# A DLRM forward pass on eight cores: two magnitude instructions for a table instead of four, another gather plan, another start

### What is the reference?

```python
x = _mlp(dense_x, bot, sigmoid_last=False)               # 13 -> 512 -> 256 -> 64
pooled = jax.vmap(lambda tab, ix: jnp.take(tab, ix, axis=0).sum(axis=1))(tables, indices)
                                                         # 26 tables of 12500 x 64, 20 lookups for a sample
Tcat = jnp.concatenate([x[:, None, :], jnp.transpose(pooled, (1, 0, 2))], axis=1)
Z = jnp.einsum('bim,bjm->bij', Tcat, Tcat)               # products of all pairs of the 27 vectors
R = jnp.concatenate([x, Z[:, li, lj]], axis=1)           # li, lj: below the diagonal
return _mlp(R, top, sigmoid_last=True)                   # 415 -> 512 -> 256 -> 1
```

### What was edited?

Four things change together. From table 3 on, ScalarE takes the magnitudes of a table in two instructions, of chunks 0 and 1 (56 rows) after unit 1 and of chunks 2 and 3 (42 rows) after unit 5; before, it took one for each chunk, after units 0, 2, 4 and 6. The gathers of a bag are paced by a number of units that is the same for all bags (23 or 24), and a bag is summed in the first period whose unit 2 comes at least four units after the last of them; before, bags had two or three whole periods. VectorE takes the maximum of chunk 1 of table 1 as well as of table 0, and the steps that lead to the scale of table 1 stand one unit earlier. The zero stores move from between the loads of table 2 to between those of table 3, in six pieces, without the half of `newest` that is always overwritten, and the copy of the dense vector into `slots` moves from period 0 to period 2.

```diff
-FIRST_BAG = 2
+BAG_SUM_SLOT = 2
+GATHER_FROM = 10
+LANDING_UNITS = 4
 PACE = 2
...
-def bag_period(C, bags, n):
-
-    return FIRST_BAG + (C - 1 - FIRST_BAG) * n // (bags - 1)
+def gather_unit(C, units, bags, bag):
+
+    until = units * C + BAG_SUM_SLOT - LANDING_UNITS
+    return GATHER_FROM + (until - GATHER_FROM) * bag // bags
+
+
+def bag_period(C, units, bags, n):
+
+    landed = gather_unit(C, units, bags, n + 1) + LANDING_UNITS
+    return -(-(landed - BAG_SUM_SLOT) // units) - 1
...
-        second_hi_slot = {5: 0, 6: 1, 8: 2}
+        second_hi_slot = {4: 0, 6: 1, 8: 2}
...
-        abs_slot = {0: 0, 2: 1, 4: 2, 6: 3}
-        MAX_PIECE = 1
+        ABS_PAIRS, PAIRED_FROM = ((0, 1), (2, 3)), 3
+        abs_slot = {1: 0, 5: 1}
+        MAX_PIECE, MAX_TABLES = 1, 2
...
-        early_slot = {ROWMAX_SLOT: 3, SPREAD_SLOT: 4, TOP_SLOT: 5, EXP_SLOT: 5, SCALE_SLOT: 5}
+        early_slot = {ROWMAX_SLOT: 2, SPREAD_SLOT: 3, TOP_SLOT: 4, EXP_SLOT: 4, SCALE_SLOT: 4}
...
                 for q in range(NP):
                     load_chunk(2, q)
-                    if q == 1:
-                        for whole in (slots[:, :, :].rearrange("p s k -> p (s k)"),
-                                      newest[:, :, :, :, :].rearrange("p h s k i -> p (h s k i)")):
...
+                for q in range(NP):
+                    load_chunk(3, q)
+                    zero(slot_blocks[:, q * blocks:(q + 1) * blocks, :])
+                    if q < TILES:
+                        zero(newest[q * D:(q + 1) * D, TILES - 1 - q, :, :, :].rearrange(
+                            "p s k i -> p (s k i)").rearrange("p (a x) -> p a x", x=BANK))
...
-                    first = PERIOD_OF[n - 1] if n > 0 else 0
-                    periods = PERIOD_OF[n] - first
+                    first, end = gather_unit(C, UNITS, BAGS, n), gather_unit(C, UNITS, BAGS, n + 1)
...
-                            pool.wait_ge(unpacked, UNITS * (first + 1) + UNITS * periods * l // L + 1)
+                            pool.wait_ge(unpacked, first + (end - first) * l // L)
...
+                def sum_abs_pair(t, i):
+                    q0, q1 = ABS_PAIRS[i]
+                    act.wait_ge(bound_act, abs_done(t, i))
+                    act.wait_ge(chunk_loaded[t % 2][q0], 16 * (t // 2 + 1))
+                    own = slice(FIRST_ROW[q0], FIRST_ROW[q1 + 1])
+                    nc.scalar.activation(absolute[:, 0:own.stop - own.start, :], raws[t % 2][:, own, :], ACT.Abs,
+                                         accum_out=bound[:, t, NP - 1 - i:NP - i])._wait_ge(
+                        chunk_loaded[t % 2][q1], 16 * (t // 2 + 1)).then_inc(bound_act, 1)
...
                         if t > 0 and t + 2 < C and u in abs_slot:
-                            sum_abs(t + 2, abs_slot[u])
-                        if t == 0 and u == UNITS - 1:
+                            sum_abs_pair(t + 2, abs_slot[u])
+                        if t == DENSE_PERIOD and u == DENSE_SLOT:
                             slot_dense()
...
+                    if q == MAX_PIECE:
+                        max_piece(1)
```

More of the change, by code:

```diff
@@ L55, in group_shapes, with slot_order @@
     return HS, groups, units, span
-def bag_period(C, bags, n):
-    return FIRST_BAG + (C - 1 - FIRST_BAG) * n // (bags - 1)
-def slot_order(C, G, tiles):
+def gather_unit(C, units, bags, bag):
[4 more added lines that the diff above has]
+    return -(-(landed - BAG_SUM_SLOT) // units) - 1
+def slot_order(C, G, tiles, units):
     order = [None]
-    finished_in = {bag_period(C, tiles * G, tiles * (g + 1) - 1): g for g in range(G)}
+    finished_in = {bag_period(C, units, tiles * G, tiles * (g + 1) - 1) - 1: g for g in range(G)}
     for p in range(1, C + 1):
@@ L115, in build_program @@
     M1, M2 = NTOP[1] // P, NTOP[2] // P
-    order = slot_order(C, G, TILES)
-    PERIOD_OF = [bag_period(C, BAGS, n) for n in range(BAGS)]
+    order = slot_order(C, G, TILES, UNITS)
+    PERIOD_OF = [bag_period(C, UNITS, BAGS, n) for n in range(BAGS)]
     bag_in = {p: n for n, p in enumerate(PERIOD_OF)}
@@ L221, in build_program @@
         weighted_s = sb(ctx, "weighted_s", [P, ALL_SUBS, HS, LANES], BF16)
-        absolute = sb(ctx, "absolute", [P, max(PIECES), D], BF16)
+        absolute = sb(ctx, "absolute", [P, max(PIECES[0] + PIECES[1], PIECES[2] + PIECES[3]), D], BF16)
         bound = sb(ctx, "bound", [P, C, NP + 2])
@@ L286, in build_program @@
         bot_needs = [0] * K1 + [K1] * K2 + [K1 + K2]
-        bottom_after = {1: (0,), 2: (1,), 4: (2, 3), 6: (4,), 7: (5,), 8: (6,)}
-        assert sum(bottom_after.values(), ()) == tuple(range(len(bot_steps))) and max(bottom_after) < UNITS
+        bottom_after = {1: (0,), 2: (1,), 4: (2, 3), 5: (4,), 6: (5,), 8: (6,)}
+        relu_after = {1: (0,), 2: (1,), 3: (2, 3), 5: (4,), 6: (5,), 8: (6,)}
+        for plan in (bottom_after, relu_after):
+            assert sum(plan.values(), ()) == tuple(range(len(bot_steps))) and max(plan) < UNITS
         summed_slot = [-(-FIRST_ROW[q + 1] // ROWS_PER_UNIT) - 1 for q in range(NP)]
@@ L305, in build_program @@
         FIRST_PAIRS = (ONEHOT_LEAD + 1) // 2
-        abs_slot = {0: 0, 2: 1, 4: 2, 6: 3}
-        MAX_PIECE = 1
+        ABS_PAIRS, PAIRED_FROM = ((0, 1), (2, 3)), 3
+        abs_slot = {1: 0, 5: 1}
+        MAX_PIECE, MAX_TABLES = 1, 2
         head_abs_after = {3: 2, 4: 3}
         HEAD_SPREAD_AFTER = 5
-        first_abs_slot = {0: (1, 1), 1: (1, 2), 2: (1, 3), 3: (2, 0), 4: (2, 1), 5: (2, 2), 6: (2, 3)}
+        first_abs_slot = {0: (1, 2), 1: (1, 3), 3: (2, 0), 4: (2, 1), 5: (2, 2), 6: (2, 3)}
+        DENSE_PERIOD, DENSE_SLOT = 2, 5
         ROWMAX_SLOT, SPREAD_SLOT, TOP_SLOT, EXP_SLOT, SCALE_SLOT = 7, UNITS, UNITS + 1, UNITS + 1, UNITS + 2
-        early_slot = {ROWMAX_SLOT: 3, SPREAD_SLOT: 4, TOP_SLOT: 5, EXP_SLOT: 5, SCALE_SLOT: 5}
+        early_slot = {ROWMAX_SLOT: 2, SPREAD_SLOT: 3, TOP_SLOT: 4, EXP_SLOT: 4, SCALE_SLOT: 4}
         def bound_table(step, t, u):
@@ L325, in build_program @@
         LO_TAKE_SLOT, POOL_SLOT = 1, 4
-        BAG_SUM_SLOT, BAG_TURN_SLOT, BAG_SLOT_SLOT = 2, 5, 7
+        BAG_TURN_SLOT, BAG_SLOT_SLOT = 5, 7
         SET_SLOT = 8
-        assert len(abs_slot) == NP
+        assert len(abs_slot) == len(ABS_PAIRS) and MAX_TABLES < PAIRED_FROM and len(ABS_PAIRS) <= NP
         def abs_done(t, q):
-            return NP * t + q - (1 if NP * t + q > MAX_PIECE else 0)
+            if t >= PAIRED_FROM:
+                return abs_done(PAIRED_FROM - 1, NP) + len(ABS_PAIRS) * (t - PAIRED_FROM) + q
+            return NP * t + q - sum(NP * t + q > NP * own + MAX_PIECE for own in range(MAX_TABLES))
         def bags_before(p):
@@ L412, in _, with zero @@
                     load_chunk(2, q)
-                    if q == 1:
-                        for whole in (slots[:, :, :].rearrange("p s k -> p (s k)"),
-                                      newest[:, :, :, :, :].rearrange("p h s k i -> p (h s k i)")):
[L416 to L420, removed]
+                def zero(dst):
+                    sp.dma_start(dst, zeros[0:dst.shape[0], :].rearrange("p (a x) -> p a x", a=1).to_broadcast(
+                        [dst.shape[0], dst.shape[1], BANK])).then_inc(slots_zeroed, 16)
+                slot_blocks = slots[:, :, :].rearrange("p s k -> p (s k)").rearrange("p (a x) -> p a x", x=BANK)
+                blocks = P * QUAD // BANK // NP
+                sp.wait_ge(zeros_made, 1)
+                for q in range(NP):
[4 more added lines that the diff above has]
+                            "p s k i -> p (s k i)").rearrange("p (a x) -> p a x", x=BANK))
+                for t in range(4, C):
                     for q in range(NP):
@@ L601, in _ @@
                     count_unit(0, u)
+                    for i in bottom_after.get(u, ()):
+                        bottom(i)
                     if u == HEAD_SPREAD_AFTER:
                         spread_max(0)
-                    for i in bottom_after.get(u, ()):
-                        bottom(i)
                 pe.wait_ge(bot_act, len(bot_steps))
@@ L731, in slot_dense @@
                 def slot_dense():
-                    act.wait_ge(slots_zeroed, 32)
+                    act.wait_ge(slots_zeroed, 16 * (NP + TILES))
                     act.wait_ge(bot_act, len(bot_steps))
@@ L741, in _ @@
                     unpack_unit(0, u)
+                    for i in relu_after.get(u, ()):
+                        bottom_relu(i)
                     if u in head_abs_after:
                         sum_abs(0, head_abs_after[u])
-                    for i in bottom_after.get(u, ()):
-                        bottom_relu(i)
                 for q in range(HI_BEFORE):
@@ L849, in onehot_pair, with max_piece @@
                     tt(onehot_c[:, n % RINGP, 0:s1 - s0, :, :, :], cols, mask, ALU.mult).then_inc(onehots_ready, 1)
-                def max_piece():
-                    nc.vector.tensor_reduce(bound[:, 0, MAX_PIECE:MAX_PIECE + 1], raws[0][:, chunk(MAX_PIECE), :], AX.XY,
```

(18 more changed lines are left out.)

### What does the profiler show before the change?

One profiled execution on the slowest core, in us unless ns is written; L12 is line 12 of the kernel. 1 busy time (PEld: TensorE's weight loads), 2 busy tenths in 40 slices (PEclk: granted clock), 3 DMA queues, 4 the chain that ended last, 5 costly groups with the idle time before them and its releaser, 6 DMA issues.

```text
span 507.6 us, 12102 instructions; the slowest of 8 cores (501.4 to 507.6 us)
## 1 busy us (share of the span) xinstructions
PE 426.7 (84%) x4604; PEld 326.6 (64%) x4604; DVE 438.9 (86%) x651; ACT 427.6 (84%) x631; POOL 315.4 (62%) x175
## 2 busy tenths in 40 slices
PE   0688597799698999797989878988998988889797
PEld 0455365487576778575768556776677856567595
DVE  6797597799599999999999959999999999999122
ACT  3778798589679999998999988899999999984135
POOL 3017688888657577667878877665476546876000
PEclk9998799799889999999999989999899999999899
DMA  7889676465647646546657645665565663616000
GB/s 194 258 234 380 202 203 183 105 182 139 163 122 217 173 138 207 181 136 206 190 153 196 168 120 168 178 192 163 187 195 156 193 182 108 185 12 198 4 1 1
DMA packets 34789, 83.40 MB, mean 164 GB/s; under 512 B 20766, under 2 KB 20895, under 8 KB 34604
## 3 DMA queue, kind: packets, MB, share of 16 engines
q1 hardware_dynamic: 15276, 77.38, 45.8%
q0 software_dynamic: 19456, 5.25, 10.6%
HBM read 79.47 MB, written 0.00 MB: 157 GB/s over the span
## 4 chain that ended last, share of the span: by engine, by line
ACT 27%; DVE 23%; DMA 21%; issue 20%; PE 5%; POOL 3%; SPq 0%; DVEq 0%; POOLq 0%; ACTq 0%
ACT absolute L669 12%; DMA rows<-table,look 11%; ACT counts L660 10%; DVE parts L895 7%; DMA raw_first<-counted 7%; DVE onehot_p L841 4%; DMA raw_last<-counted 4%; DVE parts L886 4%; DVE onehot_c L849 3%; ACT feats L376 3%; POOL rows L449 3%; PE ps L511 2%; PE ps L572 2%; DVE feats L376 1%; DVE newest L909 1%
## 5 line engine op out<-in xcount | busy, mean ns | idle before, releaser
L449 POOL DMA_INDIRECT rows<-table,look x160 | 311.5, 1947 | 153.2 <-issue 74.2
L511 PE MATMUL ps<-counts,parts 128*128 128x256 fp8e3 x2156 | 291.1, 284 | 0.2 <-ACT counts L660 0.2
L660 ACT CAST counts<-ps 128x990 int32<-128x990 f32 (+1 forms) x198 | 218.0, 1135 | 18.5 <-PE ps L497 17.6
L511 PEld LDWEIGHTS ps<-counts,parts 128*128 128x128 f16 x2156 | 199.3, 99 | 53.1 <-ACT counts L660 0.4
L497 PE MATMUL ps<-onehot_c,onehot_p 60*128 60x99 bf16 x1892 | 82.1, 214 | 47.6 <-ACT counts L660 26.6
L497 PEld LDWEIGHTS ps<-onehot_c,onehot_p 60*128 60x128 bf16 x1892 | 51.9, 97 | 84.2 <-ACT counts L660 47.9
L841 DVE TENSOR_TENSOR onehot_p<-iota_by_lane,place 128x1280 bf16<-128x1280 bf16 (+1 forms) x110 | 81.3, 739 | 0.7
L895 DVE SCALAR_TENSOR_TENSOR parts<-raw_first,coef,parts 128x1792 f16<-128x1792 f32 (+1 forms) x44 | 81.3, 1847 | 0.5
L895 DVE SCALAR_TENSOR_TENSOR parts<-raw_last,coef,parts 128x1792 f16<-128x1792 f32 (+1 forms) x44 | 81.2, 1847 | 0.5
L669 ACT ACTIVATE absolute<-raw_first 128x1792 bf16<-128x1792 f32 (+1 forms) x43 | 64.8, 1506 | 16.4 <-DMA raw_first<-counted 16.1
L669 ACT ACTIVATE absolute<-raw_last 128x1792 bf16<-128x1792 f32 (+1 forms) x44 | 66.5, 1511 | 6.1 <-DMA raw_last<-counted 5.9
(11 more groups left out here) (61 smaller groups left out, 186.3 us busy)
## 6 DMA issues: line engine op xcount, KB each, us to landing
raw_first<-counted SPq DMA_DIRECT2D x33, 896.0 KB, 5.9
raw_last<-counted SPq DMA_DIRECT2D x33, 896.0 KB, 5.4
raw_first<-counted SPq DMA_DIRECT2D x11, 448.0 KB, 4.8
raw_last<-counted SPq DMA_DIRECT2D x11, 448.0 KB
rows<-table,look POOLq DMA_INDIRECT x160, 5.4
slots<-zeros SPq DMA_DIRECT2D x1, 2048.0 KB, 13.0
wt<-w_top SPq DMA_DIRECT2D x1, 1792.0 KB, 9.7
newest<-zeros SPq DMA_DIRECT2D x1, 1024.0 KB, 15.7
```

The costliest lines, as they stand in the source:

```text
L449: nc.gpsimd.indirect_dma_start(rows[:, n % RING, l % SUMS, :], None, tables[n // TILES], bass.IndirectOffsetOnAxis(ap=look[:, n, l:l + 1]. ...
L511: mm = nc.tensor.matmul(acc[t % 2][:, 0:B], parts[:, j, :], count_bytes[t % 2][:, j % COLS, 0:B, j // COLS], start=(j == 0), stop=(j == SP ...
L660: nc.scalar.copy(counts[t % 2][:, :, u * UG * GS:(u * UG + g) * GS].rearrange("p c (g h s) -> p h g c s", h=HALVES, s=HS), unit_ps[n % 2][ ...
```

### What were the times without the change?

| | before |
|---|---|
| median of 3 runs | 505.26 us |
| the profiled execution, its own time | 509.32 us |
| its slowest core, span from first to last instruction | 507.6 us (the eight: 501.4 to 507.6) |
| VectorE busy | 438.9 us, 86% |
| ScalarE busy | 427.6 us, 84% |
| TensorE matmul busy | 426.7 us, 84% |
| GpSimd busy | 315.4 us, 62% |
| granted TensorE clock, mean of a core | 0.963 to 0.976 |
| median from issue to landing, a chunk of 28 rows (896 KB) | 5.9 and 5.4 us (two buffers) |
| zero store of `slots`, 2048 KB, and of `newest`, 1024 KB | 13.0 and 15.7 us |

### What did the forecast say?

The prediction took VectorE to set the pace between 75 and 430 us, idle there almost only before the bag sums. It summed 505.3 - 18 (gathers) - 6 (start) + 11 (pairs) = 492.3 us, with a range of 482 to 504 us.

### What happened to the run time?

Run time stayed within half a per cent, down by 0.4%.

The change takes next to nothing off: 504.68 us (median of 20 runs, 502.08 to 507.16) against 506.49 us of the kernel before (20 runs in the same jobs), a ratio of 0.996 with a 95% interval of 0.994 to 0.9979. A ratio here is the time of a kernel over that of the kernel before. The prediction was 492 us.

The account below looks back on a forecast made before the run.

Parts of the forecast that it names:

- VectorE's 19.6 us of waits before the bag sums: VectorE, 75 to 430 us: four waits for gathers; the even plan removes 18 us, all off the end.
- the new start: At the start: moved zero stores and a maximum taken over by VectorE cut its waits for magnitudes; 6 us less.
- the third: ScalarE, paired magnitudes from table 3 on: a longer chain makes it fall behind, giving back 0.6 us in 18 periods, 11 us.
- ScalarE's wait for chunk 1: ScalarE already waited 1.37 us for chunk 1; the pair needing it stands a unit earlier, with nothing unpacked during the wait.
- its strongest way to the other side: ScalarE, held some 5 us at the pair, starves TensorE: 2.1 us in 18 periods, 38 us, 519 us; slower by over 1%: 0.11.
- a pair saves ScalarE time: ScalarE's magnitude instructions: fixed part some 0.2 us each, so pairing saves 0.5 us for a table.

### Why was the prediction wrong?

It forecast 492 us; 504.68 us was measured, outside its range of 482 to 504. It summed three terms, -18, -6 and +11 us; the runs give about -16, -3.5 and +17.5.

- That VectorE's 19.6 us of waits before the bag sums come off the end, 18 us of them, held. With the even gather plan alone the kernel took 0.9682 of the time before, 16 us less, and no bag sum waited. Two details of the reasoning did not fit: three of the four waits were of bags with two periods, but the fourth, 3.2 us, was of the last bag, which has three; and by the code that bag's gathers may start at the same unit in both plans, and only the last of them comes three units earlier.
- That the new start gives 6 us was too high. The kernel with the gather plan and the new start was 2.3 us faster by the medians, 3.5 us by the ratios, than the kernel with the gather plan alone, both with four magnitude instructions. VectorE's waits for the maxima of tables 1 and 2, 2.5 and 5.5 us before, were none and 2.3 us after, so about 6 us of waiting did go. Against it stands the maximum of chunk 1 that VectorE took over, 2.0 us, which the sum put at nothing.
- **The step that failed is the third: that the pairs, two magnitude instructions for a table instead of four, give back 0.6 us in each of 18 periods, 11 us.** They give back 17.5 us, 0.9 us in each of the 19 periods that have them (38 such instructions). With the magnitudes in four instructions and all else as after, the kernel took 488.86 us (0.9613), and the pairs alone made the kernel before 15 us slower (1.0295). This is the main cause of the measured outcome: what the gathers gained, the pairs cost.
- Its reason was off too. It was argued mainly from ScalarE's wait for chunk 1; that wait is 8.6 us in the middle of the run against 8.5 before, and where each pair was cut in two at its place it was nil on the slowest core and the time stood at 506.93 us all the same. What grew is what ScalarE leaves undone meanwhile. Two pieces in a row take 3.3 us of ScalarE, with no counting bank emptied; TensorE, with banks for two units, waited 36.2 us for unpacks in the middle of the run, not 16.6, and up to 4.3 us at once. Then ScalarE waited 17.2 us for TensorE (3.4 with the four instructions back), and VectorE 11.6 us for maxima that came late (3.9). Over the whole span VectorE waited 42.5 us, not 29.3. The prediction had this as its strongest way to the other side, TensorE running dry in every period, at 38 us, and left it out of its sum. It is the right mechanism at about half its price.
- What shows it: with the pairs cut in two but left in their places the time stayed at 506.93 us (1.0022); with the same four instructions after units 1, 2, 4 and 5, so that an unpack stands between any two, it was 486.55 us (0.9612). So it isn't the instruction's size, and not the place of the first or the last piece, but the stretch without an unpack. With the second pair one unit sooner it was 497.88 us (0.9841) and no maximum came late in the middle of the run: 6 us come from where that pair stands, while TensorE's wait stays at 35.1 us. How the rest of the 17.5 us divides between the way over the maxima and other ways was not separated.
- Part of the way leads over the clock. On one core TensorE stood 3.90 us; during this pause its granted clock fell from 1.00 to 0.50, the 1.2 GHz level, and eleven matmuls took 2.53 us behind it, not 1.43. The cores' mean clock was 0.963 to 0.976 before, 0.949 to 0.972 after, and 0.979 to 0.986 with the four instructions after units 1, 2, 4 and 5. How much of the 17.5 us is the clock's and how much the standing still was not separated. The Trainium skill, in "TensorE: Matmul & The Clock Gate", section "What's actually happening", says that the default state is throttled and activity releases the throttle; the trace agrees, with 0.50 from 166 us on, in a pause that began at 162.5 us, and 1.00 from 173 us, behind some 6 us of matmuls.
- That a pair saves ScalarE time held, 0.6 us for a table where 0.5 was forecast (the fixed part of an instruction, put at 0.2 us, is nearer 0.3 by the durations it was taken from, 0.99 and 1.70 us): the two take 3.3 and 2.5 us, four instructions three times 1.8 and once 1.0 us. It was worth 3 us at the end, by the run with the pairs cut in two.
- The Trainium skill has both sides, in "Perfetto Trace Analysis", section "Optimizing Scalar/DVE Operations": larger operations can raise throughput where the engine is saturated, and where ScalarE isn't saturated but causes bubbles on other engines, "breaking up instructions may allow work to be completed sooner". Here the second sentence decides, with a reservation: ScalarE is 84% busy over the span, and cutting the instructions alone brought nothing (1.0022); the unpacks had to come between the pieces (0.9612).

### What carries over to other kernels?

Before work is joined on an engine that also empties PSUM, compare the longest stretch in which it empties nothing with what TensorE can do on the banks that are free: here, with banks for two units, 3.3 us was too much, whether as one instruction or as two, and 1.8 us was not. The larger instructions saved 0.6 us for a table; the hold is paid by TensorE, in this case also by its clock, and then by whoever waits for both. And when one of several joined changes removes waits worth 16 us and the time stands still, undo the others one by one before calling those waits slack.

### What did the runs show of the hardware?

What had not been expected is that so short a pause was enough. In the midst of steady work TensorE stood for 3.90 us, from 162.5 us on, and its granted clock was 1.00 up to 165 us, 0.50 from 166 to 172 us, 1.00 again from 173 us. So this hold of ScalarE cost twice, once as idle time and once as slower matmuls behind it: eleven took 2.53 us, not 1.43.
